# Attention with a gate scan: one order of logits and maxima across tile borders, and 32 tiles written out

### What is the reference?

```python
def _L0_attn_ref(x, norm_w, W_v, W_a, W_out):      # D = 256, M = 16, H = 16
    h = _rmsnorm(x, norm_w)
    v = (h @ W_v.T).reshape(B, T, H, M)
    gate_logits = (h @ W_a.T).reshape(B, T, H, M, M + 1)
    gates = jax.nn.softmax(gate_logits, axis=-1)
    a0 = gates[..., 0]
    A = gates[..., 1:]
    A_t = jnp.moveaxis(A, 1, 0)
    u_t = jnp.moveaxis(a0 * v, 1, 0)
    def step(state, inp):
        At, ut = inp
        new = jnp.einsum('bhij,bhj->bhi', At, state) + ut
        return (new, new)
    _, ys = jax.lax.scan(step, jnp.zeros((B, H, M)), (A_t, u_t))
    h_out = jnp.moveaxis(ys, 0, 1).reshape(B, T, D)
    return x + h_out @ W_out.T
...
x = x + 0.5 * _L0_ffn_ref(_layernorm(x), ...)
x = x + _L0_attn_ref(_layernorm(x), ...)
x = x + 0.5 * _L0_ffn_ref(_layernorm(x), ...)
```

### Which lines change?

All iterations are written out by a Python loop, so that slots, addresses and the values of the semaphore waits are constants. The slots come from a table for 16 pairs (two tiles): 1, 2, 0 repeated for pairs 0 to 12 and then 0, 2, 0. TensorE turns and subtracts the last pairs of a tile after the first logits of the next. Where a pair has the slot of the pair two before it (pairs 5 and 7 of odd tiles), the subtraction and the turn come ahead of its logits. ScalarE's order follows, and a slot's wait is worked out from its last user.

```diff
 
 
 ROWS_OF_PAIR = 2 * M
+
+
+SLOT = [(p + 1) % 3 for p in range(13)] + [0, 2, 0]
 
 def attention(nc, g, a):
     with ExitStack() as ctx:
...
 
         def iterations(eng, body):
 
-            for it in range(LAG_A):
-                body(it, it // 2, it % 2, turn_of(it))
-            with eng.Fori(0, (TILES - 2 * LAG_A) // 6) as q:
-                for u in range(LAG_A, LAG_A + 6):
-                    body(6 * q + u, 3 * q + u // 2, u % 2, turn_of(u))
-            for it in range(TILES - LAG_A, TILES + LAG_A):
-                body(it, it // 2, it % 2, turn_of(it))
-
-        def turn_of(it):
-
-            return PAIRS_OF_HEADS * it % 3
+            for it in range(TILES + LAG_A):
+                body(it, it // 2, it % 2)
+
+        def slot(par, j):
+
+            return SLOT[(PAIRS_OF_HEADS * par + j) % (2 * PAIRS_OF_HEADS)]
+
+        def last_user(par, j):
+
+            p = PAIRS_OF_HEADS * par + j
+            ago = next(d for d in range(1, 2 * PAIRS_OF_HEADS) if SLOT[p - d] == SLOT[p])
+            return (0, j - ago) if j >= ago else (1, j - ago + PAIRS_OF_HEADS)
 
         def on(it, lag):
 
...
                         i += 1
                 return last
 
-            def slot_free(it, j):
-
-                if not (early(it, 1) and j < 3):
-                    pe.wait_ge(ex_ok, PAIRS_OF_HEADS * it + j - 2)
-                if j == 2 and on(it, LAG_A):
-                    pe.wait_ge(ot_full, it - LAG_A + 1)
-                if j == 4:
-                    pe.wait_ge(v_sb, it + 1)
-                if j == 5 and ahead(it):
-                    pe.wait_ge(ht_full, it + 2)
-                if j == 7 and on(it, LAG_A):
-                    pe.wait_ge(o_sb, it - LAG_A + 1)
+            def slot_free(it, par, j):
+
+                back, i = last_user(par, j)
+                if early(it, back):
+                    return
+                pe.wait_ge(ex_ok, PAIRS_OF_HEADS * (it - back) + i + 1)
+                if i == 1:
+                    pe.wait_ge(v_sb, it - back + 1)
+                if i == 2 and ahead(it - back):
+                    pe.wait_ge(ht_full, it - back + 2)
+                if i == 4 and on(it - back, LAG_A):
+                    pe.wait_ge(o_sb, it - back - LAG_A + 1)
+                if i == 7 and on(it - back, LAG_O):
+                    pe.wait_ge(ot_full, it - back - LAG_O + 1)
 
             def logits(par, j, r):
                 for s in range(2):
...
 
             pe.wait_ge(ident_b_ok, 1)
             pe.wait_ge(spread_ok, 1)
-            h_transpose(0, 0, 2)
+            h_transpose(0, 0, slot(1, 7))
 
             def values(par, r):
                 for c in range(KD):
...
                     last = product(beside[r][:, c], ot, [x[:, :, c * P:(c + 1) * P] for x in wo])
                 last.then_inc(o_ok, 1)
 
-            def body(it, q, par, rot):
+            def maxima_off(it, par, j):
+
+                if j < 2 and on(it, 1):
+                    subtract(it - 1, PAIRS_OF_HEADS - 2 + j, slot(1 - par, PAIRS_OF_HEADS - 2 + j))
+                if j >= 2 and on(it, 0):
+                    subtract(it, j - 2, slot(par, j - 2))
+                if j == 0 and on(it, 1):
+                    turn_maxima(it - 1, PAIRS_OF_HEADS - 1, slot(1 - par, PAIRS_OF_HEADS - 1))
+                if j >= 1 and on(it, 0):
+                    turn_maxima(it, j - 1, slot(par, j - 1))
+
+            def body(it, q, par):
                 for j in range(PAIRS_OF_HEADS):
+                    r = slot(par, j)
+                    soon = j >= 2 and slot(par, j - 2) == r
+                    if soon:
+                        maxima_off(it, par, j)
                     if on(it, 0):
-                        slot_free(it, j)
+                        slot_free(it, par, j)
                     elif j == 4:
                         pe.wait_ge(ex_ok, PAIRS_OF_HEADS * TILES)
+                        pe.wait_ge(ot_full, it - LAG_A + 1)
                     elif j == 7 and on(it, LAG_O):
                         pe.wait_ge(o_sb, it - LAG_A + 1)
                     if j == 0 and on(it, 0):
                         pe.wait_ge(ht_lo, it + 1)
-                    r = (rot + j) % 3
                     if j == 1 and on(it, 0):
                         values(par, r)
                     if j == 2 and on(it, 0) and ahead(it):
...
                         out_transpose(it, r)
                     if on(it, 0):
                         logits(par, j, r)
-                    if j == 0 and on(it, 1):
-                        subtract(it - 1, PAIRS_OF_HEADS - 1, (rot + 2) % 3)
-                    if on(it, 0):
-                        if j >= 2:
-                            subtract(it, j - 2, (r + 1) % 3)
-                        if j >= 1:
-                            turn_maxima(it, j - 1, (r + 2) % 3)
-                if on(it, 0):
-                    subtract(it, PAIRS_OF_HEADS - 2, (rot + PAIRS_OF_HEADS - 2) % 3)
-                    turn_maxima(it, PAIRS_OF_HEADS - 1, (rot + PAIRS_OF_HEADS - 1) % 3)
+                    if not soon:
+                        maxima_off(it, par, j)
 
             iterations(pe, body)
 
...
                     act.wait_ge(x_add, k)
                 act.activation(halves(out_rows), beside[r], ACT.Copy, scale=1.0 / WS).then_inc(o_sb, 1)
 
-            def body(it, q, par, rot):
-                if on(it, 1):
-                    exponential(it - 1, 1 - par, PAIRS_OF_HEADS - 1, q - (1 if par == 0 else 0), (rot + 2) % 3)
-                if on(it, LAG_A):
-                    out_columns(it - LAG_A, (rot + 2) % 3)
+            def body(it, q, par):
                 for j in range(PAIRS_OF_HEADS):
-                    r = (rot + j - 2) % 3
-                    if on(it, 0):
-                        if j >= 2:
-                            exponential(it, par, j - 2, q, r)
-                        if j >= 1:
-                            copy_maxima(it, j - 1, (r + 1) % 3)
-                        if j == 3:
-                            values(it, par, r)
-                        if j == 4 and ahead(it):
-                            h_columns(it + 1, 1 - par, r)
-                        if j == 5 and (not isinstance(it, int) or it + 2 < TILES):
-                            h_row(it + 2, par)
-                            x_self(it + 2)
+                    i = (j - 2) % PAIRS_OF_HEADS
+                    r = slot(1 - par if j < 2 else par, i)
+                    if j < 2 and on(it, 1):
+                        exponential(it - 1, 1 - par, i, q - (1 if par == 0 else 0), r)
+                    if j == 1 and on(it, LAG_A):
+                        out_columns(it - LAG_A, r)
+                    if j >= 2 and on(it, 0):
+                        exponential(it, par, i, q, r)
+                    if j == 0 and on(it, 1):
+                        copy_maxima(it - 1, PAIRS_OF_HEADS - 1, slot(1 - par, PAIRS_OF_HEADS - 1))
+                    if j >= 1 and on(it, 0):
+                        copy_maxima(it, j - 1, slot(par, j - 1))
+                    if j == 3 and on(it, 0):
+                        values(it, par, r)
+                    if j == 4 and on(it, 0) and ahead(it):
+                        h_columns(it + 1, 1 - par, r)
+                    if j == 5 and (not isinstance(it, int) or it + 2 < TILES):
+                        h_row(it + 2, par)
+                        x_self(it + 2)
                     if j == 6 and on(it, LAG_A):
                         output(it - LAG_A, r)
-                if on(it, 0):
-                    exponential(it, par, PAIRS_OF_HEADS - 2, q, (rot + PAIRS_OF_HEADS - 2) % 3)
-                    copy_maxima(it, PAIRS_OF_HEADS - 1, (rot + PAIRS_OF_HEADS - 1) % 3)
 
             iterations(act, body)
 
...
 
             dve.engine_nop().then_inc(scales_ok, 1)
 
-            def maximum(it, h, rot):
+            def maximum(it, par, h):
                 j = h // 2
-                r = (rot + j) % 3
+                r = slot(par, j)
                 if h % 2 == 0:
                     dve.wait_ge(l_ps, PAIRS_OF_HEADS * it + j + 1)
                 dve.tensor_reduce(mx[r][:, h % 2 * M:h % 2 * M + M],
```

More of the change, by code:

```diff
@@ L1274, in _ @@
                 x_self(k)
-            h_columns(0, 0, 2)
+            h_columns(0, 0, slot(1, 7))
             def exponential(it, par, j, uses, r):
@@ L1308, in output, with body @@
                 act.activation(halves(out_rows), beside[r], ACT.Copy, scale=1.0 / WS).then_inc(o_sb, 1)
-            def body(it, q, par, rot):
-                if on(it, 1):
-                    exponential(it - 1, 1 - par, PAIRS_OF_HEADS - 1, q - (1 if par == 0 else 0), (rot + 2) % 3)
-                if on(it, LAG_A):
-                    out_columns(it - LAG_A, (rot + 2) % 3)
-                for j in range(PAIRS_OF_HEADS):
-                    r = (rot + j - 2) % 3
-                    if on(it, 0):
-                        if j >= 2:
-                            exponential(it, par, j - 2, q, r)
-                        if j >= 1:
```

(14 more changed lines are left out.)

### Where does the old version spend its time?

How to read it: one execution, slowest core, us unless ns; L and a number is a source line. 1 busy time by engine, 2 the same in 40 slices (tenths; PEclk the granted TensorE clock), 3 DMA queues, 4 the chain that set the end, 5 groups by cost and what they waited for, 6 DMA issues and landing times. The chain is left out here.

```text
span 2133.0 us, 46957 instructions
## 1 busy us (share of the span) xinstructions
PE 1623.1 (76%) x14384; PEld 1293.6 (61%) x14385; DVE 1462.8 (69%) x4210; ACT 822.2 (39%) x1551; POOL 910.7 (43%) x1290
## 2 busy tenths in 40 slices
PE   0376799999993577777777777777258799999983
PEld 0365689999972344545544544555137699999973
DVE  0658654454568389989989989999956654544565
ACT  0455544444432333333333333333153244444431
POOL 0027622222137466656656656666300722222165
PEclk9998899999995799999999999999658999999997
DMA  9320223222325288787877877878506012122135
GB/s 159 126 80 1 62 72 99 89 97 90 99 85 175 69 212 208 202 205 182 206 200 182 207 195 184 210 192 218 141 11 251 21 60 64 59 66 61 50 91 152
DMA packets 214243, 273.74 MB, mean 128 GB/s; under 512 B 78289, under 2 KB 193745, under 8 KB 209745
## 3 DMA queue, kind: packets, MB, share of 16 engines
q1 hardware_dynamic: 200336, 234.65, 41.4%
q0 software_dynamic: 13760, 37.26, 6.4%
HBM read 149.70 MB, written 122.16 MB: 127 GB/s over the span
## 5 line engine op out<-in xcount | busy, mean ns | idle before, releaser
L444 PE MATMUL psum<-work,expert_weights 128*128 128x256 f16 x5280 | 629.4, 277 | 27.7 <-DVE work L828 25.5
L444 PEld LDWEIGHTS psum<-work,expert_weights 128*128 (+1 forms) x5280 | 523.6, 100 | 100.9 <-DVE work L828 12.7
L1147 PE MATMUL psum<-gate_weights,work 128*128 128x272 f16 (+1 forms) x3840 | 459.7, 274 | 125.1 <-ACT expert_weights L1282 53.0
L1147 PEld LDWEIGHTS psum<-gate_weights,work 128*128 128x128 f16 x3840 | 339.8, 101 | 205.5 <-ACT expert_weights L1282 116.0
L940 POOL DMA_INDIRECT work<-token_rows,tokens_of_slots x156 | 147.6, 946 | 467.4 <-PE psum L370 440.6
L1282 ACT ACTIVATE expert_weights<-psum 128x544 f32<-128x544 f32 x256 | 159.6, 623 | 452.4 <-PE psum L1180 452.4
L459 PE MATMUL psum<-expert_weights,work 128*128 (+1 forms) x2640 | 327.2, 274 | 8.4 <-DVE work L834 8.3
L826 DVE SCALAR_TENSOR_TENSOR work<-work,psum 128x512 f32<-128x512 f32 x220 | 150.9, 686 | 265.4 <-ACT work L625 265.2
L459 PEld LDWEIGHTS psum<-expert_weights,work 128*128 128x128 f16 x2640 | 254.9, 98 | 38.4 <-issue 7.7
L632 ACT ACTIVATE work<-work 128x512 f16<-128x512 f32 x220 | 138.5, 630 | 351.0 <-DVE work L828 351.0
L834 DVE TENSOR_TENSOR work<-work 128x512 f16<-128x512 f32 x220 | 158.4, 720 | 165.7 <-ACT work L632 165.7
(11 more groups left out here) (155 smaller groups left out, 1505.6 us busy)
## 6 DMA issues: line engine op xcount, KB each, us to landing
gates<-expert_weights SPq DMA_DIRECT2D x128, 576.0 KB, 5.0
expert_weights<-gates SPq DMA_DIRECT2D x128, 576.0 KB, 7.6
slot_outputs<-gate_weights SPq DMA_DIRECT2D x78, 256.0 KB, 2.1
expert_weights<-in_w SPq DMA_DIRECT2D x18, 512.0 KB, 10.7
split_weights<-expert_weights SPq DMA_DIRECT2D x18, 512.0 KB, 2.9
expert_weights<-split_weights SPq DMA_DIRECT2D x1, 9216.0 KB, 37.2
token_rows<-gate_weights SPq DMA_DIRECT2D x2, 4096.0 KB, 14.6
expert_weights<-in_W_a SPq DMA_DIRECT2D x17, 256.0 KB, 4.1
```

What stands on the lines that cost most here:

```text
L444: last = pe.matmul(ps[:, h, c * ITEM:(c + 1) * ITEM], g.wf[:, bass.ds(wbase + off, P)], xt[par][:, lx, k], start=(i == 0), stop=(i == 5))
L1147: last = pe.matmul(out, left[:, l, k], right[r][:, k], start=(i == 0), stop=(i == 5))
```

### How fast was the old version?

| what | value |
| --- | --- |
| median of 3 runs | 2128.51 us |
| the profiled execution's own time, and its span | 2135.1 us, 2133.0 us |
| TensorE matmul busy | 1623.1 us (76%) |
| VectorE, ScalarE, GpSimd busy | 1462.8, 822.2, 910.7 us |
| mean granted clock of TensorE | 0.932 |
| VectorE busy in a 40.00 us stretch of attention (1020 to 1060) | 38.06 us |
| TensorE busy in the same | 30.81 us |
| share of the DMA engines in the same | 0.78 |
| a scan step of VectorE inside the loop, from one maximum to the next | 1.46 us (1124.09 to 1125.55) |
| the same in a tile that is written out | 1.36 us (1424.81 to 1426.17) |

### Did it help?

New time over old: 1.0285, so slower.

The changed kernel takes 2191.11 us (median of 4 runs, 2184.51 to 2197.89) against 2129.5 us before in the same comparison: a ratio of 1.0285, interval 1.0243 to 1.0327. The forecast was 2100 us.

What follows compares the result with a forecast made beforehand. VectorE was taken to set the pace in the attention stage. From 2128.5 us, 16 us for loop returns and 14 us for constant waits came off and 2 us for the new order was added: 2100 us, range 2086 to 2117.

Steps and rivals of the forecast that it cites:

- The loop's three returns: At the loop's border VectorE stands 2.85 us, then waits 2.90 us for logits; about 5.3 us a return, 16 us in all.
- constant waits: Written-out tiles take 24.01 us instead of the loop's 24.62 us; 0.6 us each for 24 tiles, 14 us gained.
- The two close reuses: Pairs 5 and 7 of odd tiles: TensorE turns the previous pair's maxima first, so VectorE waits 1.0 and 1.3 us.
- 2.3 us in two tiles: The summed VectorE wait estimated for pairs 5 and 7 of every odd tile, 1.0 and 1.3 us.
- a longer lead: Other waits that the new order's longer lead removes, perhaps cancelling its 7 us loss; so only 2 us was counted.
- 2 us for the whole new order: Net loss of border waits gone against close reuses: 0.5 us for 14 to 16 tile pairs, 7 us, counted as 2.
- The border waits: VectorE's waits at both tile borders, 0.47 us and 0.41 us just before, were to go: about 1.8 us in two tiles.
- the rest is given back in waits for TensorE: In written-out tiles steps take 1.36 instead of 1.46 us, but the tile gains only 0.6 us.
- The strongest way to the other side: 32 close reuses cost 2 us each, 64 us; constant waits bring nothing, TensorE limits: 2148 us; slower had chance 0.05.

### Why was the prediction wrong?

The main cause of the 61.6 us (2129.5 to 2191.11 us) is the granted clock of TensorE. In every odd tile two pairs of logits, 5 and 7, take the slot used two pairs earlier (close reuses), TensorE has several short waits there, and in most odd tiles its clock falls to 0.50 twice, for some 3.4 and 6.8 us in the tile from 1214 to 1244 us. With added matmuls in those waits the clock stayed at 1.00 and the kernel took 2138.08 us instead of 2191.11 us, with the same order and slots. With slots in plain turn, and so no such reuse, the clock was at 1.00 too and the kernel took 2138.54 us. The second cause, worth 42 us, is the new order at the tile borders; writing out the loop gave 35 us back.

- **The loop's three returns were to give 16 us and constant waits 14 us.** Right in mechanism and near in size: with the old order kept and only the loop written out, the kernel took 2096.74 against 2132.09 us, 35.4 us less. No cost of the longer code shows. One kernel does not part the two gains, but the trace before allows an estimate: the two tiles about the second return took 28.46 + 27.76 = 56.22 us, where two of the next four took 48.8 us on the mean, so a return cost some 7.4 us and not 5.3 us, and three of them 22 us. Of 35 us that leaves 13 us for constants, which fits 24 tiles at 24.4 us against the 23.85 us of a tile written out.
- **The two close reuses were priced at 1.0 and 1.3 us of VectorE's wait.** At full clock they are 1.10 and 1.04 us, so the chain (turn, logits, maximum) was read rightly. This is the step that failed: the price was built on the 1.76 us from a turn to the maximum behind it in the kernel before, where the logits between them run at full clock, 1.55 us for a pair, and the sum had no term for the clock. They ran at half clock, the waits were 2.42 and 2.68 us, and pair 0 behind them ran slow too. An odd tile took 29.31 us, an even one 25.30 us, and the whole kernel 53 us more than with the clock held. The kernel before showed what a wait of TensorE, there a long one, can do to the pair behind it, 2.90 instead of 1.55 us at the loop's return:

```profile
1108.72 2.90 PE L1147 MATMUL psum<-gate_weights,work 128*128 128x272 f16 x12 [4.05 <-issue]
```

- **At full clock the close reuses cost less than the 2.3 us in two tiles that they were charged.** With the clock held two tiles took 50.3 us with close reuses and 50.4 us without. The even tile won back what the odd one lost (23.98 and 26.34 us). Pairs 6 and 0 behind the close reuses take slots last used four pairs earlier and start without a wait, which is the likely reason; it was not tried alone. The prediction thought it possible that a longer lead wins waits back, so its 2 us for the whole new order were too high in this part and far too low for the clock and the borders.
- **The border waits (0.47 and 0.41 us, 0.9 us a tile) were to go with one order throughout.** This step failed too. Only the 0.47 us at pair 0 went. With the new order and slots in plain turn the wait at pair 7 was still 0.41 to 0.42 us, new ones came at pairs 2 and 4 (0.60 and 0.84 us), and the tile became longer: 25.21 us against 23.85 us with the old order, 2138.54 against 2096.74 us, 42 us in all. The old order did the subtraction of pair 6 and the turn of pair 7 before the next tile and the subtraction of pair 7 before its values, so the 24 matmuls of the values and the logits of pair 1 overlapped the exponential that frees the slot of pair 2. The new order puts that subtraction behind them, and pair 2 waits 1.15 us. With the subtraction moved ahead of them the kernel took 2107.3 us, 31 us less; the other 11 us were not taken apart.
- **The limit was named wrongly for the written-out tile.** VectorE paces the loop's tiles (a step of 1.46 us, and in most of them one wait of 0.41 us). At 1.36 us a step the cycle of logits, subtraction, exponential and freed slot on TensorE and ScalarE shares the limit: moving one subtraction on TensorE, with VectorE's work unchanged, took a tile from 25.21 to 24.17 us. The prediction said that the rest is given back in waits for TensorE and still summed VectorE's waits alone.
- **The strongest way to the other side** charged each close reuse 2 us and came to 2148 us, with 0.05 for slower. It had the right place and missed the clock and the new order's cost at the borders.

The sum with measured terms: 2129.5 - 35 (written out) + 42 (order at the borders) + 55 (close reuses, 53 of it by the clock) = 2191.5 us, against 2191.11 us measured. The terms are the steps from one kernel to the next, so that they add up is no proof of its own.

### What carries over to other kernels?

Where the producer's cycle (here logits, maxima, subtraction, exponential, slot free) is nearly as long as the consumer's, removing a visible wait of the consumer need not be a gain: follow the cycle through the slots in the new order and ask what stands between each release and its cause. A change that adds dependent waits on TensorE, even of a microsecond or less each, is to be priced with the matmuls behind them at the lower clock as well, as a possible case; here not every such wait brought it on. And the granted clock is to be read in windows of 1 us: over 100 us it read 0.90 here, which says neither where it fell nor how far. Two parts of a change (writing out, reordering) are to be tried apart: here one gained 35 us and the other lost 97 us.

### What did the hardware show that was not expected?

- The granted clock fell to 0.50 where no wait of TensorE in that tile was longer than 1.23 us; in the two microseconds before each fall TensorE was busy for 0.29 and 0.63 us, and for 0.28 and 0.40 us. A wait of 1.39 us in the tile behind, with logits before and after it, did not bring the clock down. Adding matmuls, more work, made the kernel 53 us faster.
- The fall is not tied to a place in the program: at the same pair the same kernel had it in 12 of 15 odd tiles and not in the other three.
- The same scan step of VectorE took 1.46 us inside the loop and 1.36 us in written-out code, and a tile took 24.2 to 24.6 us inside the loop, away from its returns, and 23.85 us written out.
- A return of the loop stopped VectorE for 2.85 us. The Trainium skill, page "Advanced Engine Details and Errata", section "Control Flow Timing", gives about 108 ns for a compare-and-branch; the measured stop is 26 times that, so more than the branch lies in it, and what else the return of this loop waits for was not tried.
